# Second attention, first heads: layernorm root on ScalarE, head 0's first columns swapped by DMA, head 1 projected by token groups

**Profiler page.** How to read it: one execution, slowest core, us unless ns; L and a number is a source line. 1 busy time by engine, 2 the same in 40 slices (tenths; PEclk the granted TensorE clock), 3 DMA queues, 4 the chain that set the end, 5 groups by cost and what they waited for, 6 DMA issues and landing times.

```text
span 377.7 us, 6968 instructions; the slowest of 8 cores (373.4 to 377.7 us)
## 1 busy us (share of the span) xinstructions
PE 339.6 (90%) x2298; PEld 281.9 (75%) x2298; DVE 286.3 (76%) x782; ACT 253.0 (67%) x555; POOL 162.9 (43%) x141
## 2 busy tenths in 40 slices
PE   7866857799998999888999999999999999888996
PEld 2455536688788999767789888888888887675885
DVE  5876785866757747867988889889888898537886
ACT  2698777598335334176888888888888788842751
POOL 6199013055205100235666555556665435350444
PEclk9998778899999999798999999999999999989999
DMA  4799700000000000055543122344421221000001
GB/s 104 276 305 299 196 2 0 3 0 3 2 0 0 3 2 2 0 176 160 167 107 119 35 52 50 92 111 115 111 56 31 55 47 39 2 0 2 1 3 56
DMA packets 11880, 26.23 MB, mean 69 GB/s; under 512 B 2490, under 2 KB 3652, under 8 KB 11716
## 3 DMA queue, kind: packets, MB, share of 16 engines
q1 hardware_dynamic: 11844, 25.78, 24.0%
HBM read 17.39 MB, written 0.52 MB: 47 GB/s over the span
## 4 chain that ended last, share of the span: by engine, by line
PE 69%; DVE 15%; ACT 8%; issue 6%; DVEq 0%; ACTq 0%
PE bank L1674 13%; PE bank L1742 9%; PE bank L1769 8%; PE bank L1713 6%; PE bank L1264 6%; PE bank L1789 6%; PE bank L1756 4%; PE bank L2108 3%; PE bank L2087 3%; PE bank L1292 3%; ACT a_probs L694 2%; DVE a_nmax L786 2%; PE bank L828 2%; ACT a_pT L803 2%; PE bank L899 1%
## 5 line engine op out<-in xcount | busy, mean ns | idle before, releaser
L1468 POOL TENSOR_TENSOR c_turn<-c_raw,cosT 128x512 f32<-128x512 f32 (+2 forms) x34 | 44.5, 1309 | 79.7 <-ACT c_raw L1498 75.5
L1426 POOL TENSOR_TENSOR c_w_lo<-c_w_raw,c_high 128x512 fp32r<-128x512 f32 x32 | 51.7, 1621 | 23.4 <-ACT c_high L1420 23.4
L1769 PE MATMUL bank<-c_pT,c_v 128*128 128x512 f32 (+2 forms) x192 | 47.7, 360 | 0.0
L1674 PE MATMUL bank<-c_xT,c_high 128*128 128x512 f32 (+2 forms) x144 | 45.0, 397 | 0.5 <-issue 0.5
L1742 PE MATMUL bank<-c_qkT 128*128 128x128 f32 (+3 forms) x128 | 40.0, 435 | 4.4 <-issue 4.4
L266 DVE CUSTOM_DVE_ANT_0 bank<-bank,causal 128x128 f32<-128x128 f32 (+1 forms) x64 | 30.9, 502 | 15.4 <-PE bank L1742 15.2
L694 ACT ACTIVATE a_probs<-bank,a_nmax 128x128 f16<-128x128 f32 (+1 forms) x64 | 31.3, 534 | 13.0 <-DVE a_nmax L786 12.4
L1264 PE MATMUL bank<-b_gu_hi,b_xT 128*128 128x352 f32 x128 | 35.8, 340 | 1.9 <-DVE b_hid L1118 1.8
L1498 ACT ACTIVATE c_raw<-bank,c_bias 128x512 f32<-128x512 f32 (+2 forms) x34 | 22.5, 662 | 21.4 <-PE bank L1674 21.4
L1594 DVE TENSOR_TENSOR c_qkT<-c_turn,c_cross 128x512 f32<-128x512 f32 (+2 forms) x34 | 36.3, 1067 | 0.6
L1515 ACT ACTIVATE c_probs<-bank,c_nmax 128x128 f32<-128x128 f32 (+1 forms) x64 | 33.8, 528 | 4.3 <-DVE c_nmax L266 2.6
(11 more groups left out here) (263 smaller groups left out, 896.6 us busy)
## 6 DMA issues: line engine op xcount, KB each, us to landing
c_cross<-c_raw SPq DMA_DIRECT2D x60, 128.0 KB, 2.3
c_w_raw<-in_c SPq DMA_DIRECT2D x1, 4096.0 KB, 33.1
c_w_raw<-in_c SPq DMA_DIRECT2D x4, 1024.0 KB, 5.0
b_gu_raw<-in_b SPq DMA_DIRECT2D x2, 1408.0 KB, 15.0
b_dn_raw<-in_b SPq DMA_DIRECT2D x1, 1664.0 KB, 20.8
d_up_raw<-in_d SPq DMA_DIRECT2D x4, 256.0 KB, 3.3
d_dn_raw<-in_d SPq DMA_DIRECT2D x4, 256.0 KB, 3.4
xres<-x SPq DMA_DIRECT2D x4, 128.0 KB, 2.8
```

The lines of the kernel that those rows point to most:

```text
L1426: pool.tensor_tensor(head_low(h)[:, cols], head_raw(h)[:, cols], head_high(h)[:, cols].bitcast(F32), ALU.subtract).then_inc(w_lo, 1)
L1468: pool.tensor_tensor(turn[:, j, cols], raw[:, h % 2, j, cols], cosT[:, cols], ALU.mult).then_inc((first_cos if first else qk_cos)[j], 1)
L1674: last = pe.matmul(dst[:, tokens], head_part(a, h, at + c * HD1, HD1), c_xT[m][:, c, tokens], start=(k == 0), stop=(k == 3 * NC - 1))
L1769: last = pe.matmul(c_ps_z[:, j * P:S], v[a][:, (h // 2) % 2, j, (h % 2) * HD1:(h % 2 + 1) * HD1], c_pT[m][:, T_AT[j]:T_AT[j + 1]], start=( ...
```

**Starting point.**

| | before |
|---|---|
| median of 3 runs | 380.01 us (378.78 to 380.02) |
| profiled execution: its own time, span of its slowest core | 379.37 us, 377.7 us (core 0) |
| spans of the 8 cores | 373.4 us (core 1) to 377.7 us (core 0) |
| busy over the span, core 0 | TensorE 90%, VectorE 76%, ScalarE 67%, GpSimd 43% |
| chain that ended last | TensorE 69%, VectorE 15%, ScalarE 8%, issue 6% |
| TensorE busy on core 0, 147 to 158 us, 158 to 170 us, 170 to 186 us, 186 to 240 us | 9.01, 10.85, 14.14, 54.00 us |
| transfers of `c_cross<-c_raw`, issue to landing | 2.3 us, median of 60 |
| head 0's sine products, two passes over 64x384 | 1.14 us |
| the slowest core's steps of the attention once it runs steadily | 10.8 us per head |

**Computes.**

```python
def _L1_attn_ref(x, W_Q, b_Q, W_K, b_K, W_V, b_V, W_O, b_O):   # x is layernorm(x)
    Q = jnp.einsum('btc,ncd->btnd', x, W_Q) + b_Q
    K = jnp.einsum('btc,ncd->btnd', x, W_K) + b_K
    V = jnp.einsum('btc,ncd->btnd', x, W_V) + b_V
    Q = _apply_rope(Q, cos, sin)       # r1 = x1*cos - x2*sin, r2 = x1*sin + x2*cos
    K = _apply_rope(K, cos, sin)
    scores = jnp.einsum('bqnd,bknd->bnqk', Q, K) / math.sqrt(d_head)
    scores = jnp.where(causal[None, None], scores, -jnp.inf)
    z = jnp.einsum('bnqk,bknd->bqnd', jax.nn.softmax(scores, axis=-1), V)
    return jnp.einsum('bqnd,ndm->bqm', z, W_O) + b_O
```

**Patch.** The root of the last tile's variance is taken by ScalarE, with one Newton round behind it. Head 0's first columns are swapped by DMA and multiplied by cosines and sines on VectorE. TensorE projects head 1 for token groups 0, 1 and 2 around head 0's last projections, and filler matmuls go. Head 0's first three rows of scores wait for the first columns alone. Head 1's rotation on VectorE stands ahead of the last inversions of step 1, TensorE's third value projection ahead of the first transposes, and ScalarE's copy of head 4's weights ahead of the loop.

```diff
@@ -315,6 +315,8 @@
         "rstd": keep("ln_rstd", [P, NT], F32),
         "sq": keep("ln_sq", [P, NT], F32),
     }
+    ln_eps = keep("ln_eps", [P, 1], F32)
+    ln_root = keep("ln_root", [P, 1], F32)
 
 
     raw1, low1 = Arena(nc, AT_RAW1, AT_HIGH1).split_in_place("c_w1", [P, RAW_FIRST, HW1])
@@ -576,6 +578,7 @@
         chain.done()
         pool.sem_inc(ident_h_made, 1)
         chain.step(pool.memset(ones16[:], 1.0))
+        chain.step(pool.memset(ln_eps[:], LN_EPS))
         chain.step(pool.memset(k_pad[:].rearrange("p a b c -> p (a b c)"), 0.0))
         chain.step(pool.memset(kT[:].rearrange("p a b -> p (a b)"), 0.0))
         chain.done()
@@ -1161,6 +1164,22 @@
 
         return layernorm_pieces(dve, chain, xres, ln, xn, c_xn_ready, tiles)
 
+    def c_last_norm(dve, chain):
+        t = NT - 1
+        mean, var = ln["mv"][:, t, 0:1], ln["mv"][:, t, 1:2]
+        rstd, above, sq = (ln[n][:, t:t + 1] for n in ("rstd", "var", "sq"))
+        chain.step(dve.bn_stats(ln["stats"][:, t, :], xres[:, t, :]))
+        c_low_xT(dve, 1)
+        chain.done()
+        dve.bn_aggr(ln["mv"][:, t, :], ln["stats"][:, t, :]).then_inc(c_var_ready, 1)
+        dve.wait_ge(c_var_ready, 1)
+        chain.step(dve.tensor_scalar(above, var, LN_EPS, None, ALU.add))
+        dve.wait_ge(c_std_ready, 1)
+        chain.step(dve.reciprocal(rstd, ln_root[:]))
+        chain.done()
+        rsqrt_newton(dve, chain, rstd, above, sq)
+        dve.tensor_scalar(xn[:, t, :], xres[:, t, :], mean, rstd, ALU.subtract, ALU.mult).then_inc(c_xn_ready, 1)
+
     def experts_in(n):
         return [(t, e) for t, e in steps_in(n) if e != E]
 
@@ -1234,11 +1253,7 @@
             if pieces:
                 pieces.pop(0)()
         b_add_residual(dve, [NT - 1])
-        stats, *others = c_normalize(dve, chain, [NT - 1])
-        stats()
-        c_low_xT(dve, 1)
-        for piece in others:
-            piece()
+        c_last_norm(dve, chain)
 
     def b_turn_x(pe, u):
         for t in range(2 * u, 2 * u + 2):
@@ -1347,12 +1362,16 @@
             if g + 2 < N_GROUPS:
                 b_transposes(pe, NT - 1, g + 2)
         c_transpose_x(pe, 1)
-        c_keep_clock(pe, 8)
+        c_project_second(pe, 1, 0)
         c_project_first(pe, 1)
-        c_keep_clock(pe, 10)
+        c_project_second(pe, 0, 0)
+        c_project_second(pe, 0, 1)
         c_transpose_x(pe, 2)
-        c_keep_clock(pe, 8)
+        c_project_second(pe, 1, 1)
+        c_keep_clock(pe, 3)
         c_project_first(pe, 2)
+        for j in range(2):
+            c_project_second(pe, j, 2)
 
 
     c_heads, c_biases, c_bo_in, c_cos, c_sin = c_in
...
+    first_swapped = [sem(f"first_swapped{j}") for j in range(2)]
+    c_var_ready, c_std_ready = sem("c_var_ready"), sem("c_std_ready")
     qk_ps = [sem(f"qk_ps{j}") for j in range(2)]
     qk_raw = [sem(f"qk_raw{j}") for j in range(2)]
     qk_cos = [sem(f"qk_cos{j}") for j in range(2)]
@@ -1403,6 +1424,12 @@
             for to, frm in ((slice(0, ROT), slice(ROT, P)), (slice(ROT, P), slice(0, ROT))):
                 sp.dma_start(cross[to, h % 2, j, :], raw[frm, h % 2, j, :]).then_inc(qk_swapped[j][h % 2], 16)
 
+    def swap_first(sp, j):
+        cols = columns_of(0, True)
+        sp.wait_ge(first_raw[j], 1)
+        for to, frm in ((slice(0, ROT), slice(ROT, P)), (slice(ROT, P), slice(0, ROT))):
+            sp.dma_start(cross[to, 0, j, cols], raw[frm, 0, j, cols]).then_inc(first_swapped[j], 16)
+
     def columns_of(h, first):
 
         if h > 0:
@@ -1459,17 +1486,15 @@
         pool.tensor_tensor(xres[:, t, :], xres[:, t, :], c_bo[:], ALU.add).then_inc(c_res_ready, 1)
 
     def c_pool(pool):
-        def cos_part(h, j, first=False):
+        def cos_part(h, j):
             if c_real(h):
-                cols = columns_of(h, first)
-                pool.wait_ge((first_raw if first else qk_raw)[j], h + 1)
+                cols = columns_of(h, False)
+                pool.wait_ge(qk_raw[j], h + 1)
                 if h >= 1:
                     pool.wait_ge(qk_turned[j], h)
                 pool.tensor_tensor(turn[:, j, cols], raw[:, h % 2, j, cols], cosT[:, cols],
-                                   ALU.mult).then_inc((first_cos if first else qk_cos)[j], 1)
-
-        for j in range(2):
-            cos_part(0, j, first=True)
+                                   ALU.mult).then_inc(qk_cos[j], 1)
+
         def prepare_low(h, half):
             if HIGH_EARLY <= h:
                 c_low_head(pool, h, half)
@@ -1539,13 +1564,17 @@
             if HIGH_EARLY <= h:
                 c_high_head(act, h)
 
-        act.activation(c_sums[:, 1, 0:1], ident[:, 0:1], ACT.Exp)
+        act.activation(c_sums[:, 1, 0:1], ln_eps[:], ACT.Sqrt)
         c_high_xT(act, 1)
+        act.wait_ge(c_var_ready, 1)
+        act.activation(ln_root[:], ln["mv"][:, NT - 1, 1:2], ACT.Sqrt, bias=ln_eps[:]).then_inc(c_std_ready, 1)
         act.wait_ge(c_consts_ready, 1)
         for j in range(2):
             raw_head(0, j, first=True)
+        c_high_xT(act, 2)
+        act.activation(c_sums[:, 1, 0:1], ln_eps[:], ACT.Exp)
         high_v(0)
-        c_high_xT(act, 2)
+        prepare_high(HIGH_EARLY)
         for s in range(H1 + 6):
             raw_head(s - 3, 1)
             exps(s - 4, 0)
@@ -1555,7 +1584,8 @@
             if s - 3 >= 1:
                 high_v(s - 3)
             high_pT(s - 5, 1)
-            prepare_high(s)
+            if s > HIGH_EARLY:
+                prepare_high(s)
             high_pT(s - 5, 2)
             exps(s - 4, 2)
             exps(s - 4, 3)
@@ -1569,30 +1599,46 @@
     def c_vector(dve, chain):
         crossed = {}
 
-        def cross_first(j, first):
-            cols = columns_of(0, first)
-            dve.wait_ge((first_raw if first else qk_raw)[j], 1)
+        def cos_first(j):
+            cols = columns_of(0, True)
+            dve.wait_ge(first_raw[j], 1)
+            dve.tensor_tensor(turn[:, j, cols], raw[:, 0, j, cols], cosT[:, cols], ALU.mult).then_inc(first_cos[j], 1)
+
+        def cross_first(j):
+            cols = columns_of(0, True)
+            dve.wait_ge(first_swapped[j], 32)
+            crossed[0, j] = chain.step(dve.tensor_tensor(cross[:, 0, j, cols], cross[:, 0, j, cols], sinT[:, cols], ALU.mult))
+
+        def turn_first(j):
+            cols = columns_of(0, True)
+            chain.done(crossed[0, j])
+            dve.wait_ge(first_cos[j], 1)
+            dve.tensor_tensor(qkT[:, 0, j, cols], turn[:, j, cols], cross[:, 0, j, cols], ALU.add).then_inc(first_turned[j], 1)
+
+        def cross_last(j):
+            cols = columns_of(0, False)
+            dve.wait_ge(qk_raw[j], 1)
             for to, frm in ((slice(0, ROT), slice(ROT, P)), (slice(ROT, P), slice(0, ROT))):
                 crossed[0, j] = chain.step(dve.tensor_tensor(cross[to, 0, j, cols], raw[frm, 0, j, cols], sinT[frm, cols],
                                                              ALU.mult))
 
         def cross_part(h, j):
             if h == 0:
-                cross_first(j, False)
+                cross_last(j)
             elif c_real(h):
                 dve.wait_ge(qk_swapped[j][h % 2], 32 * ((h + 1) // 2))
                 crossed[h, j] = chain.step(dve.tensor_tensor(cross[:, h % 2, j, :], cross[:, h % 2, j, :], sinT[:], ALU.mult))
 
-        def turn_head(h, j, first=False):
+        def turn_head(h, j):
             if c_real(h):
-                cols = columns_of(h, first)
+                cols = columns_of(h, False)
                 chain.done(crossed[h, j])
-                dve.wait_ge((first_cos if first else qk_cos)[j], h + 1)
+                dve.wait_ge(qk_cos[j], h + 1)
                 if h >= 2:
                     dve.wait_ge(c_scores_ps, c_row(h - 2, NT - 1))
 
                 dve.tensor_tensor(qkT[:, h % 2, j, cols], turn[:, j, cols], cross[:, h % 2, j, cols],
-                                  ALU.subtract if h == 0 else ALU.add).then_inc((first_turned if first else qk_turned)[j], 1)
+                                  ALU.subtract if h == 0 else ALU.add).then_inc(qk_turned[j], 1)
 
         def low_v(part):
             if c_real(part):
@@ -1623,20 +1669,29 @@
                 dve.scalar_tensor_tensor(out=c_zT[1][:], in0=c_ps_z, scalar=c_bias[:, 2, h:h + 1],
                                          in1=c_zT[0][:].bitcast(F32), op0=ALU.add, op1=ALU.subtract).then_inc(z_lo, 1)
 
-        cross_first(0, True)
+        cos_first(0)
         c_low_xT(dve, 2)
-        turn_head(0, 0, first=True)
-        cross_first(1, True)
-        turn_head(0, 1, first=True)
+        cos_first(1)
+        cross_first(0)
+        turn_first(0)
+        cross_first(1)
+        turn_first(1)
+        cross_part(0, 0)
         low_v(0)
+
+        def rotate_rest(h):
+            turn_head(h, 0)
+            cross_part(h, 1)
+            turn_head(h, 1)
+
         for s in range(H1 + 3):
-            turn_head(s - 1, 0)
-            cross_part(s - 1, 1)
-            turn_head(s - 1, 1)
+            if s != 2:
```

(30 more changed lines are left out.)

**Estimate beforehand.** Bound: the seam's waits for VectorE's last layernorm and the rotations of heads 0 and 1. Terms gave 6.5 to 7 us on core 0, 4.5 to 5 at kept clock; slowest decides: 5.2 us less, 374.8 us, range 371.8 to 377.4.

**Outcome.** Change in run time: -1.0%.

The changed kernel takes 376.19 us (375.00 to 376.72, five runs) where the kernel before, run beside it (five runs), takes 380.01 us: the ratio is 0.990, with a 95% interval of 0.987 to 0.993, so 2.6 to 5.1 us less. All ratios in this document leave out executions in which the cores of one die ran at a lower clock and took some 5% longer.

The account below looks back on a forecast made before the run.

Parts of the forecast that it names:

- the transposes of the last tile would start 1.5 us earlier: Seam after the expert layer: norm ready 2.5 us earlier, projections put into the wait hold the transposes, so 1.5 us won.
- ScalarE's root would make the tile ready a further 1 us earlier: Last layernorm at the seam: the root on ScalarE leaves out two more rounds, about 1 us.
- head 1's projection in place of the filler: Ahead of the first scores: core 0 needs about 2.7 us of 7.5 us of projections; gain about 3 us at full clock.
- no idle time to bring the clock down: TensorE ahead of the first scores: no idle time lowers the clock; half of core 0's gain there is its clock, 0.58.
- The forecast's sum for the slowest core: Whole seam: 6.5 to 7 us on core 0, 4.5 to 5 us on a core that kept its clock.
- the swapped columns would be the last wait: Before the first scores, about 156.5 us: swap (2.3 us issue to landing) and turn wait last, against two 0.55 us passes.
- the new order would give 1.5 us, and 0.5 us more by the clock: Head 1 turned ahead of the last inversions: 1.5 us of TensorE's 2.24 us wait at 168.84 us, maybe 0.5 us low clock.
- time won here would stay won: From about 186 us on TensorE is busy without a gap, so time won at the seam should stay won.
- The alternative named in the forecast: Swap lands late, in-order TensorE idles, clock falls to half in two more stretches: about 382 us; chance of slower 0.03.

**Why the prediction was right in its direction and wrong in its main cause.**

The forecast was 5.2 us less (374.8 us); measured are 3.8 us (376.19 against 380.01 us, ratio 0.990, interval 0.987 to 0.993).

**The main cause.** The time fell because two waits of TensorE went away, and with them a stretch of low clock: TensorE no longer waits with head 0's first three rows of scores for the rotation of head 0's last 128 columns (the early rows), and head 1's rotation and the third value projection stand forward (the new order). These two alone, put into the kernel before, bring head 0's `z` (the start of the steady loop) from 36.9 to 33.5 us behind the end of the expert layer; the whole change brings it to 33.1 us. Of these 3.4 us, 1.9 us are shorter waits, measured from the one core that kept its clock before. The other 1.55 us are the clock: before, TensorE stood idle for 2.2 us ahead of head 1's scores, and behind it the granted clock was 0.50 for 3.4 us on seven of eight cores; with the two parts it never fell there. The wait alone does not bring the fall, as it came back in the changed kernel with the old order and no clock fell behind it. In the changed kernel the early rows are the larger part: taken out they cost 2.6 us in the median, the new order taken out 0.75 us. In the kernel before the two together bring the third row of scores 1.4 us forward and head 1's scores 3.1 us; how the 3.4 us divides between them was not measured there. From there on one head takes 10.82 us in both kernels, so nothing else carries the gain.

**That the transposes of the last tile would start 1.5 us earlier: right.** They start at 4.1 us, not 5.6. The reason was right too: two steps of the root on a single column took 0.90 and 0.92 us beside a multiplication on GpSimd and 0.16 us without it. With only the cosines moved off GpSimd all steps took 0.16 us. But the step from there to the end failed: with the cosines moved alone, of 1.5 us at the transposes only 0.35 us arrived at head 0's `z`. VectorE, which got 1.1 us of cosines for it, releases the next waits, and TensorE's wait ahead of the first scores grew from 1.5 to 2.2 us.

**That ScalarE's root would make the tile ready a further 1 us earlier: right, but in this kernel nothing waits for it.** The tile is ready at 2.9 us, against 4.1 us with the root on VectorE, but TensorE has finished the projections put ahead of the transposes only at 4.1 us. With the root on VectorE again the transposes moved by 0.06 us and head 0's `z` by 0.1 us. The forecast had seen that those projections hold the transposes. Without the swap it may count: the change without its swap is 1.0 us ahead of the kernel that has neither the swap nor ScalarE's root nor head 1's early projection nor the early copy of head 4's weights.

**That head 1's projection in place of the filler was worth 3 us on a core at full clock: this is the step that failed.** The first scores did come 4.0 us earlier, but the cause was another: with only the early rows taken out they came at 12.9 us, near the 13.2 us of before. With head 1 projected whole again, behind filler matmuls, the first scores stood at 9.5 us instead of 9.2 and head 0's `z` at 32.35 us. Cores with head 1 projected early, whose clock and swap were as good as in that execution, stood at 32.2 us: the term of 3 us measured 0.1 us, on two cores of one execution. The forecast read 7.5 us of projections on the chain of a core whose clock was 0.58 there and took them for the limit; on cores at full clock TensorE had been waiting 1.5 us for VectorE's turn at the end of them. It counted work moved on TensorE, and passed over one changed wait. That the total still came near is luck in part: a term of 3 us fell away, and a wait that the forecast did not name came in.

**That there would be no idle time to bring the clock down: wrong.** TensorE stood idle for 0.8 to 1.6 us ahead of the first scores on seven cores, and the clock was 0.50 for 3.4 us on six cores and for 6.8 us on one, within the first 16 us or so behind the end of the expert layer. The one core that kept its clock reached head 0's `z` at 32.7 us, those six at 33.1 to 33.7 us, the one with 6.8 us at 34.0 us. The forecast's sum for the slowest core was wrong in itself too: its terms, 6 us at the first scores, 1.5 us and 0.5 us, make 7.5 to 8 us and not 6.5 to 7. Measured on that core are 4.5 us (38.1 to 33.7 us).

**That the swapped columns would be the last wait: right, and as they landed it is a loss.** The forecast had 2.3 us from issue to landing. Four transfers stand in line on the queue, one issue of the four took 1.1 to 1.9 us instead of 0.6 us on every core, and the last transfer landed 4.5 to 5.3 us after the first was issued. They replace two passes of 0.57 us that VectorE can do while it waits for the transposed tile anyway. Without the swap head 0's `z` came 1.0 us earlier than the median with it, on all eight cores. Some of that is the clock, which stayed at 1.00 there. Where no issue was slow and the last transfer landed 4.0 us after the first issue, on two cores of the kernel with the old order, the first scores came at 8.3 us as without the swap. So it is the late landing that costs; what delays it stays open.

**That the new order would give 1.5 us, and 0.5 us more by the clock.** In the changed kernel it brings head 1's scores forward by 2.0 us, and 0.75 us of that reaches head 0's `z`. The clock was the larger effect in the kernel before: the low stretch behind the wait of 2.2 us cost 1.55 us there (36.9 us on the cores that had it, 35.35 us on the one that did not).

**That time won here would stay won: not all of it.** The twelve following heads kept it, but in the last head, where TensorE is not busy without a gap as the forecast had it but twice idle for 0.96 us, the granted clock was 0.50 for a time on seven of eight cores, where it had been on two before, and each lost 1.3 to 1.5 us there. On one such core the clock was 0.50 from 325.8 to 329.2 us. So the median core gained 2.3 us from the end of the expert layer to the end, not 3.8. Whether the change makes this likelier stays open: kernels with nearly the same start of the loop (33.0 to 33.5 us) had it on one, four and five cores, each in a single profile, and idle time ahead of it was the same where the clock fell and where it stayed. The slowest core's 3.2 us (377.7 to 374.5 us) is made of other pieces: on two cores before, the slowest among them, the clock was 0.58 in the first projections, and they reached head 0's `z` 1.2 us behind the others; and one core's expert layer ends up to 3.6 us after another's.

The alternative named in the forecast, a late swap and TensorE idling until its clock falls in two more stretches, 382 us, did not come as a time. Its mechanism did: the swap was late, and the clock fell at the first scores and again in the last head on six of the eight cores. That cost less than was won by the waits and the low stretch that went away. With the early rows taken out TensorE stood idle for up to 4.8 us, and the clock was 0.50 for up to 6.8 us behind it.

**What to carry to other kernels.**

Ask of a change that moves work into a wait which engine releases the wait's end: here work put into TensorE's wait brought 0.1 us, and loosening one semaphore wait, so that rows which need only the first columns start with them, was worth 2.6 us. Before a DMA replaces half-width passes, count its issues and landing against idle time that the passes would fill. Compare cores that are alike in clock and in the landing of their transfers: a difference of 0.8 us between two kernels shrank to 0.1 us, with the other sign, when this was done. And measure each core from an event just ahead of the change: parts that differ by 1.0 us at that point had the same total time, 0.990 of before.

**What the runs showed of the hardware.**

Beside GpSimd's product of 128x512, VectorE's 64x128 product of two SBUF operands took 1.27 us instead of 0.29, and a step on one column 0.90 instead of 0.16 us; the masked minimum with a PSUM operand took its 0.47 us. Moving GpSimd's work away from the root left the same loss in head 0's last sines (1.58 us for 0.6 on a core of the changed kernel, 1.56 us where only the cosines had been moved).

TensorE's granted clock was 0.50 for 3.4 us behind a wait of 2.2 us on seven of eight cores of the kernel before, and on all eight with only the cosines moved. It was 1.00 behind a wait of 2.4 us at the same place in the changed kernel with the old order, on seven cores. Of two cores with the same waits one can keep its clock and the other not, and at this place that was worth 1.55 us.

The swap's transfers, 64x384 columns each way, took 2.0 to 3.6 us from issue to landing over the eight cores, the last on core 0 2.2 us, and each issue 0.5 to 0.6 us on the queue but for one of 1.1 to 1.9 us on every core. The Trainium skill, page "DMA: Bandwidth & Descriptors", gives a fixed part of about 2.0 us for a transfer issued by GpSimd, in the section "Anatomy of one DMA — SWDGE (gpsimd) path". These were issued by SyncE, and the traces show 2.0 us at the least.
